# Routed expert layers: the order of layers, gate transposes and gate spreads within an image

## The diff under test

TensorE's list takes first and second layers 2 to 5 in a row, with `gates_t` after second layer 2 instead of second layer 1. The six spreads stand behind second layer 4, with the next image's tokens, router and first layers, and second layer 5, between them. ScalarE's list follows the same order. VectorE's and GpSimd's lists are as they were: VectorE does `rests` of the gates, `weigh` 0, `rests` of the next image's tokens, and then `weigh` 1 to 5.

```diff
 def body(q, u, front, norm):            # TensorE
-    first_layer(q, u, 2)
-    second_layer(q, 1)
-    gates_t(q)
-    first_layer(q, u, 3)
-    second_layer(q, 2)
+    for j in range(2, NB):
+        first_layer(q, u, j)
+        second_layer(q, j - 1)
+        if j == 3:
+            gates_t(q)
     spread(q, 0)
     if front:
         tokens_t(q + 1, 1 - u)
-    first_layer(q, u, 4)
-    second_layer(q, 3)
     spread(q, 1)
-    first_layer(q, u, 5)
-    second_layer(q, 4)
+    second_layer(q, 5)
     spread(q, 2)
+    spread(q, 3)
     if front:
         router_hidden(q + 1, 1 - u)
-    second_layer(q, 5)
-    spread(q, 3)
+    spread(q, 4)
     if front:
         first_layer(q + 1, 1 - u, 0)
-    spread(q, 4)
+        router_logits(q + 1)
+    spread(q, 5)
     if front:
-        router_logits(q + 1)
         first_layer(q + 1, 1 - u, 1)
-    spread(q, 5)
     third_layer(q)
...
 def body(q, u, front, norm):            # ScalarE
-    first_relu(q, 2)
-    second_relu(q, 1)
-    gates_high(q)
-    first_relu(q, 3)
-    second_relu(q, 2)
+    for j in range(2, NB):
+        first_relu(q, j)
+        second_relu(q, j - 1)
+        if j == 3:
+            gates_high(q)
     if front:
         tokens_high(q + 1, 1 - u)
-    first_relu(q, 4)
-    second_relu(q, 3)
-    first_relu(q, 5)
-    second_relu(q, 4)
+    second_relu(q, 5)
     if front:
         router_hidden(q + 1)
-    second_relu(q, 5)
-    if front:
         first_relu(q + 1, 0)
         first_relu(q + 1, 1)
         router_exp(q + 1)
```

## The program it belongs to

```python
rh = relu(features @ router_w1 + router_b1)
expert_logits = softmax(rh @ router_w2 + router_b2)
top_w, top_i = top_k(expert_logits, 2)
routing_weights = softmax(top_w)
h1 = relu(einsum('bsd,edh->bseh', features, expert_w1) + expert_b1)   # E = 6
h2 = relu(einsum('bseh,ehf->bsef', h1, expert_w2) + expert_b2)
expert_out = einsum('bsef,efo->bseo', h2, expert_w3) + expert_b3
sel = take_along_axis(expert_out, top_i[:, :, :, None], axis=2)
combined = sum(sel * routing_weights[..., None], axis=2)
```

## The kernel as it stood

| | |
|---|---|
| time, median of 3 runs | 3471.99 us (3460.81 to 3473.93) |
| profiled execution: its time, its span | 3493.37 us, 3491.7 us |
| routed stage on TensorE, first to last gate transpose | 386.3 to 770.8 us of the span |
| TensorE busy from 380 to 795 us | 359.84 us of 415.00 us |
| VectorE, ScalarE busy in that stretch | 218.92 us, 191.83 us |
| mean granted TensorE clock in that stretch | 0.90 of full speed |

### One profiled run, no edit

One profiled execution on the slowest core, in us unless ns is written; L12 is line 12 of the kernel. 1 busy time (PEld: TensorE's weight loads), 2 busy tenths in 40 slices (PEclk: granted clock), 3 DMA queues, 4 the chain that ended last, 5 costly groups with the idle time before them and its releaser, 6 DMA issues.

```text
span 3491.7 us, 61507 instructions
## 1 busy us (share of the span) xinstructions
PE 3092.6 (89%) x24258; PEld 1647.7 (47%) x24258; DVE 2499.6 (72%) x3633; ACT 1913.8 (55%) x2501; POOL 1266.0 (36%) x1901
## 2 busy tenths in 40 slices
PE   8946688887999969999999999999999999999993
PEld 5445344444545544444444444444544444544442
DVE  0076455545666537888888888888888888898881
ACT  0034344443444425667667667667666666676662
POOL 0033111101222112354454454454454455455455
PEclk9965789988999978999999999999999999999996
DMA  6500000000000011222222221222222212222210
GB/s 237 200 1 1 1 1 1 1 1 9 1 1 1 1 31 36 43 47 42 43 47 41 44 46 38 48 42 40 47 39 46 45 37 50 40 42 50 39 28 6
DMA packets 64342, 131.96 MB, mean 38 GB/s; under 512 B 38311, under 2 KB 38439, under 8 KB 61991
## 3 DMA queue, kind: packets, MB, share of 16 engines
q1 hardware_dynamic: 64057, 128.04, 16.8%
HBM read 38.79 MB, written 4.19 MB: 12 GB/s over the span
## 4 chain that ended last, share of the span: by engine, by line
PE 40%; DVE 13%; ACT 6%; issue 3%; POOL 1%; SPq 0%; DMA 0%; POOLq 0%; DVEq 0%
PE exp_ps_o L1755 12%; PE exp_ring L1740 10%; DVE exp_all_max L2092 7%; PE exp_ring L1717 6%; ACT exp_probs L1956 4%; PE exp_ps_m L1786 3%; PE exp_ring L1732 3%; PE exp_ps_m L1770 1%; PE exp_ps_m L1808 1%; DVE exp_mix L2174 1%; PE exp_ps_m L1843 1%; PE exp_ps_m L1803 1%; DVE exp_lg L2160 1%; PE exp_ps_m L1818 1%; PE exp_ps_m L1778 1%
## 5 line engine op out<-in xcount | busy, mean ns | idle before, releaser
L2092 DVE TENSOR_REDUCE exp_all_max<-exp_ring 128x2 f32<-128x1024 f32 (+3 forms) x1280 | 1413.1, 1112 | 223.6 <-PE exp_ring L1732 147.5
L1956 ACT ACTIVATE exp_probs<-exp_ring 128x1024 f32<-128x1024 f32 (+1 forms) x1280 | 1188.4, 938 | 546.6 <-PE exp_ring L1740 544.3
L1740 PE MATMUL exp_ring<-exp_q,exp_k 64*128 64x512 f32 (+3 forms) x3072 | 643.3, 425 | 79.4 <-DVE exp_all_max L2092 74.4
L2337 POOL TENSOR_SCALAR_AFFINE_SELECT exp_probs<-exp_probs 128x256 f32<-128x256 f32 x1024 | 411.1, 415 | 755.6 <-ACT exp_probs L1956 748.8
L1755 PE MATMUL exp_ps_o<-exp_probs,exp_v 128*32 128x512 f32 (+3 forms) x6144 | 635.5, 501 | 0.9 <-POOL exp_probs L2337 0.6
L1717 PE MATMUL exp_ring<-exp_k,exp_q 63*128 63x512 f32 (+3 forms) x3072 | 545.3, 372 | 59.8 <-ACT exp_probs L1956 44.3
L1740 PEld LDWEIGHTS exp_ring<-exp_q,exp_k 64*128 64x128 f32 x3072 | 280.0, 185 | 579.7 <-DVE exp_all_max L2092 283.9
L1717 PEld LDWEIGHTS exp_ring<-exp_k,exp_q 63*128 63x128 f32 x3072 | 289.6, 189 | 121.5 <-ACT exp_probs L1956 67.5
L1732 PE MATMUL exp_ring<-head_masks 64*128 64x128 bf16 (+1 forms) x3072 | 260.3, 243 | 0.0
L1300 ACT ACTIVATE att_probs<-att_ps_s 128x1024 f32<-128x1024 f32 x128 | 131.2, 1025 | 187.9 <-PE att_ps_s L1182 187.9
L1346 DVE TENSOR_REDUCE att_neg_max<-att_ps_s 128x1 f32<-128x1024 f32 x128 | 156.4, 1224 | 98.2 <-PE att_ps_s L1182 98.2
(11 more groups left out here) (311 smaller groups left out, 4430.1 us busy)
## 6 DMA issues: line engine op xcount, KB each, us to landing
tok_x<-x SPq DMA_DIRECT2D x16, 2176.0 KB, 9.0
exp_q<-exp_q_hi SPq DMA_DIRECT2D x512, 64.0 KB, 2.4
exp_k<-exp_k_hi SPq DMA_DIRECT2D x128, 128.0 KB, 2.4
exp_q<-exp_q_lo SPq DMA_DIRECT2D x256, 64.0 KB, 2.3
exp_k<-exp_k_lo SPq DMA_DIRECT2D x128, 64.0 KB, 2.4
exp_live<-exp_sees SPq DMA_DIRECT2D x256, 32.0 KB, 2.0
exp_q<-exp_m_rows SPq DMA_DIRECT2D x256, 4.0 KB
out<-res_xn SPq DMA_DIRECT2D x16, 256.0 KB, 2.6
```

The lines of the kernel that those rows point to most:

```text
L1740: last = nc.tensor.matmul(slot[:, e, at:at + w], k_in[n][64 * e:64 * e + 64, P * kb:P * kb + P], q_in[n][j][64 * e:64 * e + 64, q0:q0 + w] ...
L1956: nc.scalar.activation(probs[:, (NSTEP * g + step) % 3, 2 * j:2 * j + 2, 0:w], ring[2 * (NTILE * g + p) % 3][:, :, 0:w], ACT.Exp, scale=fl ...
L2092: nc.vector.tensor_reduce(out, scores, axis=AX_X, op=ALU.max, negate=True).then_inc(s["s1_max"], 1)
L2337: last = nc.gpsimd.affine_select(block, block, pattern=[[0, 2], [1, P]], base=0, channel_multiplier=-1, compare_op=ALU.is_ge, fill=zero)
```

## Timing with the edit

Change in run time: +1.5%.

The change made the kernel slower: 3526.84 us median (3523.69 to 3532.16) against 3470.05 us for the kernel before, a ratio of 1.0152 with a 95% interval of 1.0123 to 1.0181. The profiled execution has a span of 3522.0 us. That of the kernel before, at 3493.37 us, took 23 us more than its median.

What follows compares the result with a forecast made beforehand. TensorE's program-order list was taken to set the routed stage's pace, about 25.6 us an image. About 41 us gained, 50 us given back, some 4 us filled: about +5 us, clock about 0.90; forecast 3477 us, range 3456 to 3502.

Steps and rivals of the forecast that it cites:

- Waits removed: TensorE's routed-stage waits for gates, their low part and next tokens, 44.6 us, go except most of the first image's 3.7: gain about 41 us.
- Waits added: New TensorE waits ahead of spread 2, spread 3 and the logits, 3.3 us over 15 images: 50 us given back.
- Waits as a whole: TensorE, routed stage: +9 us from waits, less some 4 us before spread 4 filled by the router's hidden layer: about +5 us.
- The clock: TensorE's granted clock in the routed stage, between 1.00 and 0.80 by image, should stay about 0.90 on average.
- The case named as the way to a slower end: Thin stretch from spread 2 to logits pulls each image's clock to 0.80, 28.0 us: about 3505 us; slower by over 0.5%: 0.25.

## Review

### Why the prediction was wrong

**The main cause.** The new order leaves TensorE idle twice behind second layer 5 (1.70 us and 0.93 us), right ahead of the next image's router and logits. There its granted clock falls to the lower level, 1.2 GHz, in every image and stays there through the logits (3.58 us, mostly 1.84 us before) into the third layer. Over the stage the clock went from 0.92 to 0.79 and an image from 25.6 to 28.5 us. Useless products put into both gaps, with no wait taken away and work added, brought the ratio to the kernel before, run beside each, from 1.0152 to 1.0012 and the clock back to 0.92. They moved the router's start by nothing (6.06 us behind the next tokens' transposes with and without them), so what they changed there is the idle time alone. With only one of the two gaps filled, an image still took 28.0 or 28.6 us.

**Waits removed: right.** The prediction said that the waits for the gates, for their low part and for the next tokens, 44.6 us, would go but for the first image's share. All of them went.

**Waits added: right in kind and place, near in size.** It expected 2.0 us ahead of spread 2 (product 1 stands behind the split of the tokens on VectorE), 1.0 us ahead of spread 3 and 0.3 us ahead of the logits, 50 us together. Measured were 1.70, 0.93 and no listed wait, 43.0 us with the last image's. The work ahead of spread 2 took 2.6 us instead of the 2.3 us assumed, which is the difference in the first. Waits as a whole were to end 5 us longer; they ended 7 us shorter (51.1 to 43.7 us).

**The clock: the step that failed.** "The longer gap should keep it about where it is, 0.90 on average." No row of before stood behind that sentence. The clock went to 0.79, because the new gaps bring it down. The price was in reach: among the images of before, those at 1.00 and at 0.80 took 23.9 and 28.0 us. Four microseconds an image, between two states of one kernel, are more than any wait that the change touched. The case named as the way to a slower end (every image at 0.80 and 28.0 us, 3505 us) is what happened, with 28.5 us an image and 3527 us. The forecast gave it too little weight and cut the range at 3502 us.

What the engine did before the fall in the new order fits the Trainium skill, page "TensorE: Matmul & The Clock Gate", section "Part 1: The HAM clock gate": "the default state is throttled, and activity releases the throttle". The trace agrees: useless products in both gaps raised the clock from 0.79 to 0.92. In the kernel before the same filling gained nothing: its clock was 0.92 without and 0.90 with it. The page's section "A second HAM failure mode" tells of a kernel whose TensorE idles briefly between groups of products so often that its clock swings between two levels. Here too no wait in the middle of the stage was longer than 1.7 us, and the clock fell in every image.

**What stays open.** A gap's length doesn't tell whether the clock falls in it. A lone 0.93 us brought it down ahead of the logits (with useless products in the first gap only, 28.0 us an image). With product 1 moved ahead of the split of the tokens on VectorE, a gap of 1.51 us didn't, and the ratio was 0.9966. But about 0.7 us of products added elsewhere in that kernel, its gaps unchanged, brought the clock down ahead of the logits in 14 of 15 images (24.1 to 27.3 us, ratio 1.0089). And 3 us of idle time put into the kernel before left the logits at full clock in 10 of 15 images; there the clock fell behind the logits. So the place of a gap in time counts. Which places are safe isn't shown by these runs. Nor can the 0.9966 be called the worth of the new order: it holds for one spacing. And of the 57 us between the medians the traces place 41 us in the routed stage; where the rest arose isn't shown.

### What to carry to other kernels

Where a stage's images run at two clocks in the kernel before, price that spread first: it can exceed every wait that a new order wins. Before gathering short, dependent products (a single buffer handed to and fro) at the end of a loop, look at what full work is left to put between them, above all ahead of very narrow matmuls (here the logits went from 1.84 to 3.58 us). And to tell waits from clock, fill the gaps with useless work: if the time falls though nothing waits less, it was the clock. Check in the trace that the work behind the gap starts as early as before: here about 0.7 us of work that did delay what stood behind it cost 3.2 us an image.

### What the runs showed of the hardware

Adding work made the kernel faster (nine products an image, 28.5 to 25.2 us) and adding a little work outside the gaps made a variant of it, with product 1 ahead of the split, much slower (about 0.7 us of products, 24.1 to 27.3 us). Filling the gaps of the kernel before, where the same reasoning promised a full clock, changed nothing (ratio 1.0016, clock 0.90): its clock falls behind the logits, 16 matmuls of 6 columns, not in the gaps. One such matmul took 251 ns at the upper level and 356 ns at the lower, and the group of 16 went from 1.84 or 1.95 to 3.58 us.
